# Two orders changed in GpSimd's full step: weight split ahead of the first norm's pow, row scatters behind the pow of the attention difference

**Profiler page.** One profiled execution on the slowest core, in us unless ns is written; L12 is line 12 of the kernel. 1 busy time (PEld: TensorE's weight loads), 2 busy tenths in 40 slices (PEclk: granted clock), 3 DMA queues, 4 the chain that ended last, 5 costly groups with the idle time before them and its releaser, 6 DMA issues.

```text
span 466.6 us, 11453 instructions
## 1 busy us (share of the span) xinstructions
PE 361.5 (77%) x3700; PEld 283.9 (61%) x3700; DVE 298.6 (64%) x1058; ACT 224.0 (48%) x570; POOL 181.0 (39%) x275
## 2 busy tenths in 40 slices
PE   1657788999999999999999987966595776999200
PEld 1445566888668768778777666745473655777100
DVE  3254435776976976976977876448566565677273
ACT  2102354676566566576576567564242223444015
POOL 6211112135364364364363233322045324555462
PEclk9887789999999999999999999988889679999755
DMA  6663434754565544445335023110323723342294
GB/s 181 207 171 108 81 92 137 215 137 133 142 151 135 147 102 116 126 97 140 106 80 138 14 58 70 46 24 26 103 70 111 238 87 105 110 132 86 83 331 154
DMA packets 97482, 55.87 MB, mean 120 GB/s; under 512 B 71055, under 2 KB 90896, under 8 KB 97297
## 3 DMA queue, kind: packets, MB, share of 16 engines
q1 hardware_dynamic: 94016, 46.68, 37.9%
q0 software_dynamic: 3408, 8.46, 5.1%
HBM read 31.82 MB, written 24.22 MB: 120 GB/s over the span
## 4 chain that ended last, share of the span: by engine, by line
PE 31%; issue 27%; POOL 19%; DVE 9%; DMA 8%; ACT 4%; SPq 1%; POOLq 0%; ACTq 0%
POOL d_rows L1238 5%; PE SS L462 3%; DMA xT_in<-xT_dram 2%; PE SS L790 2%; POOL qk_g L1204 2%; POOL wgu_lo L1227 2%; PE X L462 2%; POOL x1b L1220 2%; PE SS L463 2%; PE SS L464 2%; POOL xT_lo L1197 2%; DMA d_attn<-attn_g 2%; PE SS L664 1%; PE X L472 1%; DVE m_pad L1486 1%
## 5 line engine op out<-in xcount | busy, mean ns | idle before, releaser
L1285 POOL DMA_INDIRECT d_y<-y_sb,xb x39 | 38.1, 978 | 47.6 <-DVE y_sb L1620 44.9
L953 ACT ACTIVATE arena<-SS 128x512 f32<-128x512 f32 x64 | 34.2, 590 | 31.1 <-PE SS L664 31.1
L1486 DVE TENSOR_REDUCE m_pad<-SS 128x4 f32<-128x512 f32 x64 | 39.6, 678 | 5.5 <-PE SS L589 5.5
L1217 POOL TENSOR_TENSOR rstd<-ve,neg_half 128x1 f32<-128x1 f32 x15 | 8.3, 554 | 74.9 <-DVE nm L1428 74.9
L462 PE MATMUL X<-wqkv_hi,xT_hi 128*128 128x512 f32 (+1 forms) x64 | 24.6, 385 | 14.2 <-DVE wqkv_lo L1540 9.5
L472 PE MATMUL X<-ex,v2w 128*32 128x128 f32 x512 | 25.3, 317 | 12.1 <-DVE ex L1475 12.1
L946 ACT ACTIVATE ex<-SS 128x512 f32<-128x512 f32 x56 | 28.9, 603 | 8.7 <-PE SS L535 8.7
L1458 DVE SCALAR_TENSOR_TENSOR r<-gx,rstdx,x1b 128x256 f32<-128x256 f32 x16 | 7.8, 485 | 30.7 <-POOL rstdx L1244 30.7
L472 PEld LDWEIGHTS X<-ex,v2w 128*32 128x32 f32 x512 | 13.6, 122 | 22.1 <-issue 11.3
L462 PE MATMUL SS<-wgu_hi,xbT_hi 128*128 x58 | 21.1, 364 | 7.6 <-DVE hid L1613 4.6
L1475 DVE TENSOR_SCALAR ex<-ex,ex_top 128x512 f32<-128x512 f32 x52 | 25.4, 548 | 2.4 <-ACT ex L946 2.4
(11 more groups left out here) (279 smaller groups left out, 1148.1 us busy)
## 6 DMA issues: line engine op xcount, KB each, us to landing
d_qkv<-arena SPq DMA_DIRECT2D x16, 512.0 KB, 3.8
arena<-d_qkv SPq DMA_DIRECT2D x16, 512.0 KB, 3.3
xb<-d_rows SPq DMA_DIRECT2D x39, 130.0 KB, 2.1
y_all<-d_y SPq DMA_DIRECT2D x16, 256.0 KB, 5.9
d_rows<-zero_rows SPq DMA_DIRECT2D x8, 260.0 KB, 2.8
xT_in<-xT_dram SPq DMA_DIRECT2D x16, 128.0 KB, 3.5
x_in<-x_dram SPq DMA_DIRECT2D x16, 128.0 KB, 2.9
ctxT_in<-ctxT_dram SPq DMA_DIRECT2D x16, 128.0 KB, 2.1
```

Of the source, the lines that this page charges most:

```text
L953: nc.scalar.activation(p_s[:, b], SS[b][:], ACT.Exp, scale=SCALE).then_inc(p_exped, 1)
L1285: nc.gpsimd.indirect_dma_start(d_y, bass.IndirectOffsetOnAxis(ap=xb[n % NXB][:, D:D + 1].bitcast(U32), axis=0), y_sb[n % NY][:], None, bou ...
L1486: nc.vector.tensor_reduce(m_pad[:, b, T8:T8 + 4], SS[b][:].rearrange("p (i s) -> p i s", i=4), AX, ALU.max).then_inc(s_maxed, 1)
```

**Timings so far.**

| | before |
|---|---|
| median of 3 runs | 470.61 us (468.64 to 472.28) |
| profiled execution | 468.62 us |
| span of its trace | 466.6 us |
| TensorE busy | 361.5 us, 77% |
| VectorE busy | 298.6 us, 64% |
| ScalarE busy | 224.0 us, 48% |
| GpSimd busy | 181.0 us, 39% |
| VectorE idle before r2 (L1458), put down to rstdx (L1244) | 30.7 us, 16 instructions |
| GpSimd idle before pow1 (L1217), put down to nm1 (L1428) | 74.9 us, 15 instructions |
| mean granted TensorE clock | 0.913 |

**Task.**

```python
x = layernorm(x + self_attention(x))                  # softmax(q k^T / 4) v, then wo; rope on q, k
d = rs * (cross_attention(x, ctx, mask) @ Wo.T + bo)  # scores clipped to +-50
d = (d - mean(d)) / sqrt(var(d) + eps) * gamma + beta # the "attention difference" and its norm
x = layernorm(x + d)
p, idx = top_k(softmax(x @ router), 2); p = p / sum(p)
y = sum over the two experts of p * ((silu(x @ gate_e) * (x @ up_e)) @ down_e)
x = layernorm(x + y)
```

**Patch.** In the full steps GpSimd's list gets another order. The split of the piece of expert weights stands ahead of pow1 and x1b, not behind them. The pow of the difference, powx, stands ahead of the two indirect scatters, not behind them; pow2 stays behind them. No instruction is added, removed or resized, and the other engines' lists and the later steps are the same.

```diff
@@ -1211,13 +1211,6 @@
                     nc.gpsimd.tensor_copy(x2s[tF % 2][:, 0:D], x2[:, tF, 0:D]).then_inc(x2s_done, 1)
                 if tN is not None and tN + 1 < B:
                     split_x(tN + 1)
-                if tB is not None:
-                    pool.wait_ge(ve1_done, tB + 1)
-                    hold(pool, x1_done, tB)
-                    nc.gpsimd.tensor_tensor(rstd1[:], ve1[:], neg_half[:, 0:1], ALU.pow).then_inc(pow1, 1)
-                    pool.wait_ge(x1_done, tB + 1)
-                    hold(pool, r2_done, tB - 2)
-                    nc.gpsimd.tensor_tensor(x1b[tB % 3][:], x1[:], bet_sb[:], ALU.add).then_inc(x1b_done, 1)
                 if 6 <= j < 6 + WPC:
                     i = j - 6
                     pool.wait_ge(l_gu, 16 * (i // 2) + 32)
@@ -1228,6 +1221,17 @@
                                             wgu_in[:, WW * i:WW * i + WW],
                                             wgu_hi[:].rearrange("p c f -> p (c f)")[:, WW * i:WW * i + WW].bitcast(F32),
                                             ALU.subtract).then_inc(wgu_lod, 1)
+                if tB is not None:
+                    pool.wait_ge(ve1_done, tB + 1)
+                    hold(pool, x1_done, tB)
+                    nc.gpsimd.tensor_tensor(rstd1[:], ve1[:], neg_half[:, 0:1], ALU.pow).then_inc(pow1, 1)
+                    pool.wait_ge(x1_done, tB + 1)
+                    hold(pool, r2_done, tB - 2)
+                    nc.gpsimd.tensor_tensor(x1b[tB % 3][:], x1[:], bet_sb[:], ALU.add).then_inc(x1b_done, 1)
+                if tD is not None:
+                    pool.wait_ge(vex_done, tD + 1)
+                    hold(pool, r2_done, tD)
+                    nc.gpsimd.tensor_tensor(rstdx[:], vex[:], neg_half[:, 0:1], ALU.pow).then_inc(powx, 1)
                 if tF is not None:
                     pool.wait_ge(pos_i_done, tF + 1)
                     if tF == B - 1:
@@ -1239,9 +1243,6 @@
                             d_rows, bass.IndirectOffsetOnAxis(ap=pos_i[2 * (tF % 2) + k][:], axis=0), src, None
                         ).then_inc(scattered[tF % 2], 16)
                 if tD is not None:
-                    pool.wait_ge(vex_done, tD + 1)
-                    hold(pool, r2_done, tD)
-                    nc.gpsimd.tensor_tensor(rstdx[:], vex[:], neg_half[:, 0:1], ALU.pow).then_inc(powx, 1)
                     pool.wait_ge(ve2_done, tD + 1)
                     hold(pool, x2_done, tD)
                     nc.gpsimd.tensor_tensor(rstd2[:], ve2[:], neg_half[:, 0:1], ALU.pow).then_inc(pow2, 1)
```

**Effect.** New time over old: 0.970, so faster.

| | before | after |
|---|---|---|
| median, runs side by side | 469.85 us (4 runs, 468.64 to 472.28) | 457.07 us (4 runs, 454.17 to 462.61) |
| ratio | | 0.970, 95% interval 0.962 to 0.978 |
| profiled execution, its span | 468.62 us, 466.6 us | 454.17 us, 452.1 us |
| VectorE idle before r2, put down to rstdx | 30.7 us | 3.7 us |
| GpSimd idle before pow1, put down to nm1 | 74.9 us | 56.8 us |

A forecast was written before the change was run, and what follows sets the result against it. TensorE was taken as nearly the limit, busy 16.68 of 17.63 us a full step. Nine steps at 10.4 us and three at 3.9 us sum to 14.3 us: 470.6 - 14.3 = 456.3 us, range 450 to 464 us.

The forecast's parts named there:

- TensorE nearly the limit: In the full steps TensorE was said to be busy 16.68 of 17.63 us at full clock, with little idle time left.
- VectorE's second residual (r2) sooner by 2.3 us: In each full step, r2 starts some 2.3 us sooner without the two scatters ahead; only part of that comes back.
- The split moved into idle time of GpSimd: In steps 6 to 13 the weight split moves into the 5.34 us in which GpSimd idled before pow1.
- The nine steps with all stages: Full steps with all stages: 0.91 us of waits plus 0.2 to 0.3 us hidden, 1.15 us each, 10.4 us saved.
- The last three full steps: Full steps without the first stages, where TensorE no longer fills the step: 1.3 us each, 3.9 us saved.
- The pow of the second norm (pow2) 1.5 us sooner in the loop: In full steps the scatters now delay pow2, but the loop to pow2 still ends about 1.5 us earlier.
- The expert blocks inherit the gain unchanged: The expert blocks behind the full steps were to keep the whole 14.3 us gain.
- Scatters stretched by 2.5 us: Slower case: scatters beside r2 and clips stretch, the router's transpose waits, one us a step, 482 us; chance 0.03 slower.

**Why the prediction was right.**

The main cause: in each full step VectorE's second residual waited 2.6 to 3.0 us (1.9 to 2.4 in the steps without a weight split) for a pow of 0.57 us that stood behind two indirect scatters of 2.4 us in GpSimd's list. Behind that residual VectorE's clips of the exponentials had to wait, and behind these TensorE's value products. With that pow ahead of the scatters the wait is 0.27 us and a step takes 16.17 instead of 17.63 us. This move alone, with the weight split left where it was, gives the same full steps as the whole change: 187.30 us against 187.28, and 202.54 before. Its time was 458.02 us (452.30 to 459.50) against 469.66.

The forecast was 456.3 us, 14.3 below 470.6. Measured were 457.07 us, 12.8 below the kernel before (14.0 by the ratio), and 453.47 us in a second set of runs, 16.2 below. Point by point:

- TensorE nearly the limit: right. It was busy 16.68 of 17.63 us and is now busy 16.16 of 16.17. With the pow of the second norm (pow2) moved ahead of the scatters too, a step with all stages stays at 16.17 us.
- VectorE's second residual (r2) sooner by 2.3 us, of which only a part comes back: right. The wait fell by 2.4 us in a typical step, the step by 1.47.
- The split moved into idle time of GpSimd: true, but it adds nothing once the pow is ahead. With the split left in its old place it takes 1.9 us behind x1b, and ends just about when vex, the input of the pow, is there (0.2 us before it in one typical step). Alone, with the pow still behind the scatters, the move of the split cut the eight steps that have one from 17.63 to 16.71 us, and the kernel to 464.58 us against 469.66. So the two moves shorten the same wait and must not be added: 15.2 and 7.6 us of full steps alone, 15.3 together.
- The nine steps with all stages, 1.15 us each, 10.4 us: measured 11.8. The term was too small because its hidden part was mis-sized and put in the wrong place. The waits printed as TensorE idle at the value products were 0.91 us, and 0.2 to 0.3 us more were expected in the reads of VectorE's maxima and correction, which no row showed. But from the group behind the values to the next scores both kernels need the same 13.83 us. From the first scores to the group behind the values it is 3.80 us before and 2.34 after, so 0.55 us of hidden wait lay at the value products themselves, beside the 0.91. A matmul's printed end covers part of the gap behind it. The Trainium skill, "Perfetto Trace Analysis", section "Tensor Engine Instruction", says that the profiler estimates a matmul's end and doesn't observe it; the trace agrees, with 1.46 us lost between starts where 0.91 us of idle were printed.
- The last three full steps, 1.3 us each, 3.9 us: measured 3.45, as 0.75, 1.87 and 0.83.
- The pow of the second norm (pow2) 1.5 us sooner in the loop though behind the scatters: it came 1.3 us sooner, 2.52 us behind the start of the step's first q, k and v product instead of 3.80.
- The expert blocks inherit the gain unchanged: this step missed. In the profiled run of the changed kernel the work behind the full steps took 131.56 us instead of 129.18, 2.4 us given back. It goes with TensorE's clock: 0.86 on average instead of 0.89, and one late stretch of the same work took 25.48 us at 0.61 instead of 23.63 at 0.79. A second profile of the changed kernel had 0.89 and 129.36 us. Over six profiles, of this kernel, the one before and variants with the same late code, it took 129.2 and 129.4 us at 0.89, and 130.5 to 131.6 us at 0.83 to 0.86. Within the second group the order is not that of the clock: the 131.6 us belong to 0.86. No run forced the clock by itself, so that it is the cause, and how much of the 2.4 us is its share, is read from these and not tested.
- Scatters stretched by 2.5 us, the way to a slower kernel: the first went from 1.05 to 1.24 us and the second from 0.97 to 1.01, a tenth of what it needed.

The gain missed in the nine steps (1.4 us too little) and the loss missed behind them (0 to 2.4 us) nearly cancel. The start ahead of the changed code alone differed by up to 5.2 us between the six profiles (j = 6 at 101.62 to 106.81 us), which is more than either. So the mechanism was right, but that the forecast came within 1 us of the first measured time is in part luck; the second set lay 2.8 us below the forecast.

**What to carry to other kernels.**

On an engine that goes through its list in order, put the small operation that another engine waits for ahead of the long ones that nobody waits for soon, here a pow of 0.57 us ahead of two scatters of about 1 us each. Follow the wait to the engine that is nearly full: what comes back per step is the gap there, measured between starts, and not the wait that you remove. Two moves that shorten the same wait don't add up, so price each alone: here 15.2 and 7.6 us made 15.3, the larger of the two.

**What the runs showed of the hardware.**

VectorE's clips of the exponentials and GpSimd's copy of q and k lengthened each other where they overlapped. Before, four clips took 2.01 us and the copy 0.90 us; after, the copy starts behind the clips, and they take 1.67 and 0.60 us, with the same shapes. Of the four clips, which start 0.4 us apart, only the last is long, 0.83 us instead of 0.48. The kernel before also has steps without this copy (the last line), and there its clips take 1.67 us too:

```profile
187.46 2.01 DVE L1475 TENSOR_SCALAR ex<-ex,ex_top 128x512 f32<-128x512 f32 x4
188.30 0.90 POOL L1204 COPY qk_g<-arena 128x512 f32<-128x512 f32 x1
188.65 0.83 DVE L1475 TENSOR_SCALAR ex<-ex,ex_top 128x512 f32<-128x512 f32 x1
...
273.79 1.67 DVE L1475 TENSOR_SCALAR ex<-ex,ex_top 128x512 f32<-128x512 f32 x4
```

So a part of up to 0.34 us of the 1.46 us a step may be this and not the shorter wait as such; no run took it apart. It isn't the main part: the two steps whose clips met no copy in either kernel fell as well, from 16.35 to 15.60 us and from 16.91 to 15.04. The Trainium skill, "SBUF — State Buffer", section "Who interferes with whom", says that a VectorE tensor_scalar in a two-port mode and a GpSimd operation contend for one port pair and that the second one blocks. The trace agrees that this pair disturbs itself, and in the way of one waiting for the other: the copy, begun beside the third clip, is 0.30 us longer, and the clip begun during the copy 0.35 us. No view prints the mode of the clips.
